# Query and latent products in three f32r parts, and a moved turn of the latents

## The diff under test

`w_qk`, `kvd` and the normalized columns are each kept as two f32r tiles, a high and a low part. ScalarE writes the high part, VectorE the low part as the difference. A product is then three f32r products summed in PSUM. The weights are split during three stretches of the first expert stage; the columns are split where they were copied before. In pairs 1 and 2 of the first three batches, the turn of the latents moves from ahead of block 1's value product to behind it, and the denominators of the pair before move to between the block's two score steps.

```diff
+        def split_product(bank, w_hi, w_lo, nb, a):
+
+            x_hi, x_lo = (x[:, nb % 2, :, a:a + HALF] for x in (xn_hi, xn_lo))
+            for w, x in ((w_hi, x_lo), (w_lo, x_hi), (w_hi, x_hi)):
+                for d in range(DC):
+                    last = nc.tensor.matmul(bank, w[:, d, :], x[:, d, :], start=(x is x_lo and d == 0),
+                                            stop=(w is w_hi and x is x_hi and d == DC - 1))
+            return last
...
+        def dve_weights_lo(dve, n):
+
+            dve.wait_ge(sem("weights_hi"), n + 1)
+            w, lo, hi = ((w_qk[:, n, :, :], w_qk_lo[:, n, :, :], w_qk_hi[:, n, :, :]) if n < DC
+                         else (kvd[:, :, :], kvd_lo[:, :, :], kvd_hi[:, :, :]))
+            nc.vector.tensor_tensor(lo, w, hi.bitcast(F32), ALU.subtract).then_inc(sem("weights_lo"), 1)
...
         def pe_queries(pe, slot, c, tokens, bank):
 
-            for d in range(DC):
-                last = nc.tensor.matmul(bank, w_qk[:, d, slot, :], xn_t[:, d, ds(tokens, HALF)],
-                                        start=(d == 0), stop=(d == DC - 1))
-            last.then_inc(sem("q_made"), 1)
+            split_product(bank, w_qk_hi[:, :, slot, :], w_qk_lo[:, :, slot, :], tokens // SEQ, tokens % SEQ) \
+                .then_inc(sem("q_made"), 1)
...
             nc.scalar.activation(
-                xn_t[:, :, ds(nb * SEQ + i * 2 * P, 2 * P)].rearrange("p c (j n) -> p c j n", j=2),
-                bank.rearrange("p (j c n) -> p c j n", j=2, c=DC), ACT.Copy).then_inc(sem("columns_ready"), 1)
+                xn_hi[:, nb % 2, :, i * 2 * P:(i + 1) * 2 * P].rearrange("p c (j n) -> p c j n", j=2),
+                bank.rearrange("p (j c n) -> p c j n", j=2, c=DC), ACT.Copy).then_inc(sem("columns_hi"), 1)
+
+        def dve_columns(dve, nb, i, bank):
+
+            hi, lo = (x[:, nb % 2, :, i * 2 * P:(i + 1) * 2 * P].rearrange("p c (j n) -> p c j n", j=2)
+                      for x in (xn_hi, xn_lo))
+            dve.wait_ge(sem("columns_hi"), ROW_PAIRS * nb + i + 1)
+            nc.vector.tensor_tensor(lo, bank.rearrange("p (j c n) -> p c j n", j=2, c=DC), hi.bitcast(F32),
+                                    ALU.subtract).then_inc(sem("columns_ready"), 1)
 
         def pe_latents(pe, nb, j, bank):
-            for d in range(DC):
-                last = nc.tensor.matmul(bank, kvd[:, d, :], xn_t[:, d, ds(nb * SEQ + j * HALF, HALF)],
-                                        start=(d == 0), stop=(d == DC - 1))
-            last.then_inc(sem("lat_made"), 1)
+            split_product(bank, kvd_hi, kvd_lo, nb, j * HALF).then_inc(sem("lat_made"), 1)
...
@@ before_values (TensorE)
-                        elif p in (1, 2):
-                            pe_turn_latents(pe, b + 1, p - 1, ps_x[:, :])
@@ after_values (TensorE)
-                        if p:
-                            if not last_batch and p in (1, 2):
-                                pe.wait_ge(sem("lat_rows"), 2 * (b + 1) + p)
-                            else:
-                                shift_copied(2 * g)
+                        if p and turns_latents(p):
+                            pe_turn_latents(pe, b + 1, p - 1, ps_x[:, :])
+                        elif p:
+                            shift_copied(2 * g)
                             logits_kept()
                             denominators(p - 1, 1)
@@ blocks (TensorE)
                         scores(p, 2 * d)
                         piece(2)
+                        if d == 1 and turns_latents(p):
+                            pe.wait_ge(sem("lat_rows"), 2 * (b + 1) + p)
+                            denominators(p - 1, 1)
                         scores(p, 2 * d + 1)
@@ after_values (ScalarE)
-                    if p and d == 1:
+                    if p and d == 1 and (last_batch or p not in (1, 2)):
                         copy_denominators(p - 1, 1)
@@ blocks (ScalarE)
                         exps(p, 2 * d)
+                        if d == 1 and not last_batch and p in (1, 2):
+                            copy_denominators(p - 1, 1)
                         exps(p, 2 * d + 1)
@@ ahead of the first batch, then blocks (VectorE)
                 gathered(QT + i)
+                if i:
+                    dve_columns(dve, 0, i - 1, banks[i - 1])
+            dve_columns(dve, 0, ROW_PAIRS - 1, banks[ROW_PAIRS - 1])
...
+                        if not last_batch and p == 0 and d == 1:
+                            dve_columns(dve, b + 1, 1, ps_x[:, :])
...
                         pieces(half)
+                        if not last_batch and p == 0 and d < 3:
+                            dve_columns(dve, b + 1, (0, 2, 3)[d], ps_x[:, :])
```

More of the change, by code:

```diff
@@ L95 @@
 TOKENS_AT = 10
+WEIGHTS_AT = 20
 ROWS_AT, ROWS_TILES = 2, 12
@@ L124, in build @@
         before_h = sb("before_h", [P, P], BF16)
+        arena_at = -(-nc.sbuf_base // 32) * 32
         arena_a = sb("arena_a", [P, DC * TOK])
+        xn_hi, xn_lo = (nc.alloc_sbuf_tensor_at(name, [P, 2, DC, SEQ], F32R, offset=arena_at + n * 2 * DC * SEQ * 4)
+                        for n, name in enumerate(("xn_hi", "xn_lo")))
         arena_b = sb("arena_b", [P, 8192])
@@ L135, in build @@
         keys_max_now = sb("keys_max_now", [P, SEQ], F32R)
+        w_qk_at = -(-nc.sbuf_base // 32) * 32
         w_qk = sb("w_qk", [P, DC, PAIRS, P])
+        w_qk_lo = nc.alloc_sbuf_tensor_at("w_qk_lo", [P, DC, PAIRS, P], F32R, offset=w_qk_at)
         w_vo = sb("w_vo", [P, PAIRS, D])
@@ L142, in build @@
         gate_c = sb("gate_c", [P, DC, QUAD])
+        kvd_at = -(-nc.sbuf_base // 32) * 32
         kvd = sb("kvd", [P, DC, P])
+        kvd_lo = nc.alloc_sbuf_tensor_at("kvd_lo", [P, DC, P], F32R, offset=kvd_at)
+        kvd_hi = sb("kvd_hi", [P, DC, P], F32R)
         stats = sb("stats", [P, NT, 6])
@@ L152, in build @@
         hot_late = sb("hot_late", [P, AHEAD + 1, EXPERTS], BF16)
+        hot_at = -(-nc.sbuf_base // 32) * 32
         hot_hi = sb("hot_hi", [P, 2, AHEAD, AHEAD_TILES], BF16)
         hot_id = sb("hot_id", [P, 2, AHEAD, 2, AHEAD_TILES], BF16)
+        w_qk_hi = nc.alloc_sbuf_tensor_at("w_qk_hi", [P, DC, PAIRS, P], F32R, offset=hot_at)
+        assert hot_at + DC * PAIRS * P * 4 <= nc.sbuf_base
         count_p = sb("count_p", [P, P])
@@ L165, in build @@
         shift_t = sb("shift_t", [QT, 2, P], F32R)
-        xn_t = arena_a[:, :].rearrange("p (c n) -> p c n", c=DC)
         gu_sb = arena_a[:, 0:4096].rearrange("p (e c n) -> p e c n", e=EXPERTS, c=DC)
@@ L980, in inside @@
                     act_hot_id(act, 1)
+                if t in (WEIGHTS_AT, WEIGHTS_AT + 2):
+                    act_weights_hi(act, (t - WEIGHTS_AT) // 2)
+                if t == WEIGHTS_AT + 4:
+                    act_kvd_hi(act)
             def copy_in(t, k):
@@ L1063, in inside @@
                     dve_codes_late(dve, "f1")
+                elif t in (WEIGHTS_AT + 1, WEIGHTS_AT + 3, WEIGHTS_AT + 5):
+                    dve_weights_lo(dve, (t - WEIGHTS_AT) // 2)
                 elif t >= BACK_AT:
@@ L1164, in dve_joined, with act_weights_hi, act_kvd_hi @@
                 tile_stats(t, "att")
+        def split_product(bank, w_hi, w_lo, nb, a):
[5 more added lines that the diff above has]
+            return last
+        def act_weights_hi(act, d):
+            act.wait_ge(sem("fold_copied"), 2 * PAIRS)
+            act.wait_ge(sem("tokens_f1"), 2)
+            nc.scalar.activation(w_qk_hi[:, d, :, :], w_qk[:, d, :, :], ACT.Copy) \
+                .then_inc(sem("weights_hi"), 1)
+        def act_kvd_hi(act):
+            nc.scalar.activation(kvd_hi[:, :, :], kvd[:, :, :], ACT.Copy).then_inc(sem("weights_hi"), 1)
+        def dve_weights_lo(dve, n):
[3 more added lines that the diff above has]
+            nc.vector.tensor_tensor(lo, w, hi.bitcast(F32), ALU.subtract).then_inc(sem("weights_lo"), 1)
         def pe_queries(pe, slot, c, tokens, bank):
-            for d in range(DC):
-                last = nc.tensor.matmul(bank, w_qk[:, d, slot, :], xn_t[:, d, ds(tokens, HALF)],
-                                        start=(d == 0), stop=(d == DC - 1))
-            last.then_inc(sem("q_made"), 1)
+            split_product(bank, w_qk_hi[:, :, slot, :], w_qk_lo[:, :, slot, :], tokens // SEQ, tokens % SEQ) \
+                .then_inc(sem("q_made"), 1)
         def act_queries(act, slot, c, n, bank):
@@ L1322, in pe_attention @@
             pe.wait_ge(sem("columns_ready"), ROW_PAIRS)
+            pe.wait_ge(sem("weights_lo"), DC + 1)
             for j in range(2):
@@ L1429, in shift_copied, with turns_latents @@
                     pe.wait_ge(sem("shift_copied"), u + 1)
+                def turns_latents(p):
+                    return not last_batch and p in (1, 2)
                 def before_values(p, d):
```

## What the kernel has to compute

```python
x = _layernorm(x)
q = (x @ Wq.T).reshape(b, t, 8, 64)
kv_latent = x @ Wkv_down.T
k = (kv_latent @ Wk_up.T).reshape(b, t, 8, 64)
v = (kv_latent @ Wv_up.T).reshape(b, t, 8, 64)
scores = jnp.einsum('bqhd,bkhd->bhqk', q, k) * 64 ** -0.5
attn = softmax(scores)
out = jnp.einsum('bhqk,bkhd->bqhd', attn, v).reshape(b, t, 512) @ Wo.T
```

## Where the time went without the edit

| | |
|---|---|
| time, median of 3 | 1039.93 us |
| time of the profiled execution | 1042.67 us |
| its span | 1040.5 us |
| mean granted TensorE clock | 0.968 of full speed |
| TensorE busy | 952.0 us (91%) |
| VectorE busy | 710.9 us (68%) |
| GpSimd busy | 687.4 us (66%) |
| ScalarE busy | 464.6 us (45%) |

### Its profile

The page is one execution under the profiler, slowest core; times in us unless marked ns, Lnnn a source line. Parts: engine busy times, 40 slices in busy tenths (PEclk is TensorE's granted clock), DMA queues, the critical chain, the costliest instruction groups (busy, mean ns, idle before and its releaser), DMA issues.

```text
span 1040.5 us, 14822 instructions
## 1 busy us (share of the span) xinstructions
PE 952.0 (91%) x5084; PEld 524.7 (50%) x5084; DVE 710.9 (68%) x1196; ACT 464.6 (45%) x767; POOL 687.4 (66%) x405
## 2 busy tenths in 40 slices
PE   5799786999899989999998999999999999987995
PEld 4488533444344554444446444444554444456884
DVE  5875687577777756677775477677666768866663
ACT  4474323444444344444442544344324444524663
POOL 1555610899989547767870777777547789764775
PEclk9999976999999999999999999999999999998998
DMA  9485520221212100000001000000100030015441
GB/s 331 134 218 174 163 100 1 67 52 42 67 16 77 71 1 1 1 1 1 1 1 71 1 1 1 1 1 1 72 1 1 1 122 1 1 58 173 140 141 54
DMA packets 41688, 61.52 MB, mean 59 GB/s; under 512 B 7115, under 2 KB 35279, under 8 KB 40593
## 3 DMA queue, kind: packets, MB, share of 16 engines
q1 hardware_dynamic: 23616, 31.26, 9.0%
q0 software_dynamic: 9024, 18.69, 7.0%
q10 hardware_dynamic: 8976, 10.63, 2.9%
HBM read 28.28 MB, written 26.64 MB: 53 GB/s over the span
## 4 chain that ended last, share of the span: by engine, by line
PE 66%; DVE 24%; POOL 2%; issue 2%; ACT 2%; DMA 2%; POOLq 0%; SPq 0%; DVEq 0%; ACTq 0%
PE ps_o L1397 15%; PE ps L1384 11%; DVE maxes L1197 10%; PE ps L1191 8%; PE ps L859 7%; DVE rows_store L1760 6%; PE ps_x L1171 5%; PE ps L1548 3%; PE ps_o L877 3%; PE ps_x L1419 3%; POOL arena_b L1881 2%; PE ps L843 2%; DMA x_res<-x_in 1%; PE ps_x L706 1%; PE ps_x L1263 1%
## 5 line engine op out<-in xcount | busy, mean ns | idle before, releaser
L1197 DVE TENSOR_REDUCE maxes<-ps 128x2 f32<-128x1024 f32 x256 | 310.7, 1217 | 189.0 <-PE ps L1191 188.4
L1881 POOL TENSOR_TENSOR arena_b<-arena_b 128x1024 f32<-128x1024 f32 x110 | 268.0, 2437 | 179.2 <-PE ps_o L1397 149.5
L1881 POOL TENSOR_TENSOR arena_b<-arena_b,hot_store 128x1024 f32<-128x1024 f32 x105 | 256.6, 2444 | 59.3 <-PE ps_o L1397 38.6
L1384 PE MATMUL ps<-q_split,keys_now 64*128 64x512 f32 x1536 | 206.4, 394 | 0.0
L1633 ACT ACTIVATE arena_b<-ps 128x1024 f32<-128x1024 f32 x144 | 143.3, 1023 | 100.9 <-PE ps L1384 100.9
L1384 PEld LDWEIGHTS ps<-q_split,keys_now 64*128 64x128 f32 x1536 | 146.2, 187 | 33.4 <-issue 1.6
L1397 PE MATMUL ps_o<-arena_b,latent_now 128*64 128x512 f32 x576 | 146.7, 606 | 0.4 <-ACT arena_b L1633 0.4
L1633 ACT ACTIVATE hot_store<-ps 128x1024 f32<-128x1024 f32 x112 | 111.9, 1022 | 57.8 <-PE ps L1384 57.8
L1760 DVE RECIPROCAL rows_store<-rows_store 128x256 f32<-128x256 f32 (+1 forms) x72 | 112.6, 1565 | 6.5 <-ACT rows_store L1644 6.5
L1397 PE MATMUL ps_o<-hot_store,latent_now 128*64 128x512 f32 x448 | 112.1, 603 | 0.0
L1191 PE MATMUL ps<-keys_max_now,q_split 64*128 64x512 f32 x384 | 94.0, 485 | 8.2 <-DVE maxes L1197 7.4
(11 more groups left out here) (289 smaller groups left out, 1138.1 us busy)
## 6 DMA issues: line engine op xcount, KB each, us to landing
sorted_y<-arena_b ACTq DMA_DIRECT2D x46, 128.0 KB, 2.9
x_res<-sorted_x SPq DMA_DIRECT2D x32, 130.0 KB, 2.7
x_res<-x_in SPq DMA_DIRECT2D x4, 1024.0 KB, 13.4
keys_now<-keys_next SPq DMA_DIRECT2D x4, 1024.0 KB, 4.6
sorted_x<-blank SPq DMA_DIRECT2D x2, 1560.0 KB, 6.4
scaled_x<-rows_store SPq DMA_DIRECT2D x12, 256.0 KB, 3.6
sorted_x<-blank SPq DMA_DIRECT2D x2, 1430.0 KB, 6.1
arena_a<-w_gu SPq DMA_DIRECT2D x1, 2048.0 KB, 15.5
```

Source lines behind the costliest of these rows:

```text
L1197: nc.vector.tensor_reduce(maxes[:, 2 * m:2 * m + 2], bank[:, :, :], AX_X, ALU.max) \
L1384: last = nc.tensor.matmul(ps_s[n % 2][:, a, :], keys_now[h, key, k], query[h, p, q], start=False, stop=(kt >= KT - STRIDE and query is q_h ...
L1881: nc.gpsimd.tensor_tensor(t, t, prob(k, kt).rearrange("p a n -> p (a n)"), ALU.add) \
```

## A guess before measuring

The prediction took TensorE to bound the kernel through the attention, busy for 91% of the span. Its terms, 10 + 3 - 1 = 12 us saved, gave 1028 us, with a range of 1020 to 1035 us.

## On the chip

Run time stayed within half a per cent, down by 0.34%.

| | before | after |
|---|---|---|
| time, median | 1039.93 us (13 runs, 1037.82 to 1042.59) | 1036.61 us (13 runs, 1035.61 to 1038.44) |
| time of the profiled execution | 1042.67 us | 1036.99 us |
| its span | 1040.5 us | 1035.1 us |
| mean granted TensorE clock | 0.968 | 0.964 |
| TensorE busy | 952.0 us | 943.6 us |

The ratio of the times is 0.9966, with a 95% interval of 0.9956 to 0.9976: 3.3 us faster by the medians and 3.5 us by the ratio. A second set of runs of the same change gave 0.9961 (0.9949 to 0.9974). The forecast was 12 us.

What follows compares the result with a forecast made beforehand.

Steps and rivals of the forecast that it cites:

- the three-part f32r products: In the attention blocks, each query or latent product gives back about 0.35 us; some 34 make 12 us, 10 counted.
- the moved turn of the latents: In the attention, the value product fills TensorE's wait for the keys: 0.5 us for each of six, 3 us gained.
- VectorE's subtractions in pair 0: First blocks of three batches: twelve of sixteen subtractions add about 0.4 us of new waits a batch, 1 us lost.
- The start of the attention: Before the first batch, the last subtraction delays the latents by 0.7 us, which the shorter first products about repay.
- The split of the weights: In the first expert stage, splitting the weights hides behind other work; no cost was counted.
- The way in which it could have ended slower: Attention products: two passes or unhidden weight load, 2.6 us each, 34 add 30 us, near 1067 us; slower: 0.07.

## Afterwards

### Why the prediction was right in direction and wrong in size

The prediction was 1028 us, with a range of 1020 to 1035 us; the kernel took 1036.61 us.

- **The main cause of the measured gain: the three-part f32r products.** The prediction said that a matmul of 512 columns on 128 partitions would cost what a pair on 64 partitions costs (0.23 us), so that each product gives back about 0.35 us and 34 of them, with some lost, 10 us. That held. A product went from 1.92 to 1.60 us, 32 steps of 0.32 us make 10.2 us, and with the products alone put back to f32 the kernel took 1046.61 us, 10.0 us more than the change. (The working from the trace of the kernel before was loose: 1.56 us less a fill of 0.4 us over six pairs is 0.19 us. The pairs start 0.23 us apart there, and that is the figure that held.) Why the f32 product costs more can be read from its rows: its four records start 0.43 us apart and stand for two matmuls, 0.86 us each, where an f32r matmul takes 0.23 us. The Trainium skill ("FP8 and Floating Point Precision", TensorE Precision Notes) says that true FP32 makes four passes through the array. Taking an f32r matmul as one pass, four would be 0.92 us, and 0.86 us was measured.

- **The step that failed worst: the moved turn of the latents, counted as a gain of 3 us.** By the steps between the traces it cost 0.8 us. The prediction saw that the next maximum would wait for VectorE's reduction, and left out what VectorE does behind it: it scales the value rows of the pair before. With the value product moved ahead of the turn, GpSimd's sum of exponentials, which waits for that product, starts sooner against that scaling, and the scaling took 2.52 us instead of 0.68 us; the next maximum waited for it. With the turn put back alone the scaling took 0.68 us again, the places of the turn were 0.7 us shorter, and the kernel took 1035.79 us. With the turn moved and the scaling put into an idle stretch of VectorE, the six places were 2.7 us shorter and the kernel took 1033.09 us, 3.5 us less than the change; against the turn put back the six places were 2.0 us shorter, so the move can give two thirds of the 3 us once the scaling is out of its way. In the kernel before with the moved turn alone, the scaling took 2.19 us and the kernel 1041.15 us, 1.0009 of its time (1.0000 to 1.0017). In each of these traces the stretched scaling ended 0.54 to 0.56 us after GpSimd's sum. This is told by the Trainium skill ("SBUF — State Buffer", Who interferes with whom): a VectorE instruction with two SBUF inputs contends with a GpSimd instruction that reads SBUF, the shared ports are an exclusive lock, and the order of issue decides who blocks. The traces agree: the sum began first and ended at 225.43 + 2.39 = 227.82 us, and the scaling, given out at 225.84 us, ended at 228.36 us. The trace of the kernel before had the warning in it: elsewhere, at 438.28 us, the same scaling began during a sum and took 1.67 us.

- **VectorE's subtractions in pair 0, counted as 0.4 us a batch.** They cost 0.9 us a batch (0.7 or 0.9 us in the first, by the pair of traces taken). This term was mis-sized: the subtraction stands in full between ScalarE's copy and TensorE's next turn of rows, so that the wait there went from 0.77 to 1.49 us, and another 0.2 us came in the block after it. With the subtractions of the later batches left out, the trace gained 0.9 to 1.1 us at each of the three places; the median, 1035.32 us, shows 1.3 us of that 2.9 us.

- **The start of the attention, counted as even.** It cost 2.4 us between the second traces of the two kernels, and 1.1 us between the first ones. The prediction priced the last subtraction alone (0.7 us) and took the shorter first products against it. But two of the earlier ones also pushed a later row turn back by 0.6 us each, VectorE being the pacer there, and the latents began 1.9 us later after the first turn. Counted from the first turn of rows, the first maximum came 17.1 us later in the second trace of the kernel before, 18.5 us with the products put back to f32 and the subtractions kept, and 18.2 and 18.5 us in the change. So the subtractions cost 1.4 us there, and the shorter first products repaid little or nothing: they ran at half the clock, 0.52 of full speed at 142 to 146 us, where a trace of the kernel before had 0.96. At 174 to 178 us the clock was 0.50 against 0.69, and the first block took 0.8 us more, a step that the kernel with f32 products and the same subtractions does not have. So the later latents are due to the subtractions, and the lower clock is not: it was 0.93 and 0.66 in those two stretches with f32 products, though TensorE had been as idle before. Why the split products were granted less there is open.

- **The split of the weights, counted as hidden.** No run speaks against it: in the kernel before with it alone the time was 1039.88 us, 0.9994 (0.9983 to 1.0005).

- **The way in which it could have ended slower**, with two passes or an unhidden weight load and 2.6 us a product, did not come.

Together: -10.2 + 0.8 + 2.5 + 2.4 = -4.5 us, and -4.6 us is the distance at the last maximum, where the forecast had -12. The medians lie 3.3 us apart, and 3.9 us in the second set. Behind the last maximum the span is 155.6 us in seven of the ten traces and 153.9 us in three. The seven have a granted clock of 0.91 between 910 and 930 us, the three one of 1.00. Of the three, one is of a kernel with f32r products and two are of kernels with f32 products; whether the change makes the longer end more frequent was not settled.

### What to carry to other kernels

Where plain f32 products bind TensorE, three f32r products can pay (1.60 us against 1.92 us here), but the work of splitting the operands lands on the path of whoever waits for them: price it where the consumer waits, and not by the idle share of the engine that does it. Before work is moved to fill a wait, look at which engines its end releases, and what those then collide with; the instruction that gets stretched may be one that the move does not touch. A gain of 3 us is hardly more than what one trace of a kernel differs from the next here (2.4 us), so line up the same instruction across two traces and read the steps. And before a difference in the clock is put down to a delay, look for a run that has the delay without the clock.

### What the runs showed of the hardware

- VectorE's product of two SBUF operands (128x512) took 0.68 us when it began first, and 1.34, 2.19 and 2.52 us when it was given out while a GpSimd sum (2.4 us) ran, ending 0.54 or 0.55 us after the sum. Over the ten traces, 173 of these scalings met a running sum and ended 0.55 to 0.57 us after it; 106 met none and took 0.68 or 0.69 us. GpSimd pays too when it comes second: in the kernel before its sum took 2.35 us alone and 2.90 us where it began 0.03 us after a scaling.
- VectorE's subtraction of the columns, which reads one operand from PSUM and one from SBUF, took 0.69 us at 378.70 us, although a GpSimd sum ran from 378.11 to 380.46 us.
- Six f32r matmuls in a row with six different weight tiles of 128x128 held TensorE for 1.60 us, fill included, so the weight loads of 0.19 us stayed hidden even behind matmuls of 0.23 us.
- With latents 1.9 us later and TensorE equally idle before them (4.76 us busy of 8), the granted clock in the next 4 us was 0.93 with f32 products and 0.52 with f32r ones.
